# Eight units per table load on TensorE, with expert and column packed in one word

**Trace summary.** One profiled execution on the slowest core, in us unless ns is written; L12 is line 12 of the kernel. 1 busy time (PEld: TensorE's weight loads), 2 busy tenths in 40 slices (PEclk: granted clock), 3 DMA queues, 4 the chain that ended last, 5 costly groups with the idle time before them and its releaser, 6 DMA issues.

```text
span 601.8 us, 16646 instructions
## 1 busy us (share of the span) xinstructions
PE 473.5 (79%) x6007; PEld 415.6 (69%) x6007; DVE 443.5 (74%) x1179; ACT 381.6 (63%) x708; POOL 198.1 (33%) x296
## 2 busy tenths in 40 slices
PE   4997993357999999998955696710599999999964
PEld 2576670126999999998634476600499999999963
DVE  3799758994777777777579479699577777776743
ACT  1354777714787878775557566494177777777743
POOL 9200000017445784433310000000554387744330
PEclk9998996557999999998976597955599999999987
DMA  9953231231111110040220000013211111100019
GB/s 177 257 192 81 63 101 40 83 88 43 27 25 35 49 48 29 26 168 19 87 90 1 1 1 0 2 42 109 49 31 25 26 44 47 45 24 24 29 31 306
DMA packets 37665, 38.61 MB, mean 64 GB/s; under 512 B 5350, under 2 KB 28084, under 8 KB 37588
## 3 DMA queue, kind: packets, MB, share of 16 engines
q1 hardware_dynamic: 31796, 27.69, 16.1%
q0 software_dynamic: 5056, 9.76, 5.9%
q10 hardware_dynamic: 736, 0.11, 0.2%
HBM read 23.09 MB, written 12.09 MB: 58 GB/s over the span
## 4 chain that ended last, share of the span: by engine, by line
PE 64%; DVE 24%; ACT 5%; issue 3%; DMA 2%; SPq 0%; POOL 0%; DVEq 0%; POOLq 0%; ACTq 0%
PE bank L1522 9%; PE bank L1523 7%; PE bank L1524 7%; PE bank L1545 7%; PE bank L1541 7%; PE bank L1542 7%; PE bank L1602 3%; PE bank L1445 3%; PE bank L1537 2%; PE bank L1476 2%; DVE slab_b L1120 2%; DVE rows L1043 2%; DVE slab_c L970 2%; PE bank L1402 1%; DVE sums L988 1%
## 5 line engine op out<-in xcount | busy, mean ns | idle before, releaser
L706 ACT ACTIVATE slab_c<-bank 128x512 f32<-128x512 f32 x198 | 118.2, 597 | 100.0 <-PE bank L1524 96.0
L502 POOL DMA_INDIRECT land<-routed,inv x72 | 76.9, 1068 | 285.5 <-DVE inv L1137 231.4
L1522 PE MATMUL bank<-slab_b,w1hi 128*128 x792 | 146.5, 222 | 8.2 <-DVE slab_b L1191 5.5
L1524 PE MATMUL bank<-slab_b,w1lo 128*128 x792 | 146.6, 223 | 0.0
L1523 PE MATMUL bank<-slab_b,w1hi 128*128 x792 | 146.6, 223 | 0.0
L1196 DVE SCALAR_TENSOR_TENSOR slab_c<-slab_c 128x512 f16<-128x512 f32 x198 | 136.0, 687 | 5.4 <-issue 5.1
L713 ACT ACTIVATE slab_c<-slab_c 128x512 f16<-128x512 f32 x198 | 122.8, 621 | 0.0
L1205 DVE SCALAR_TENSOR_TENSOR slab_a<-bank,gates,slab_a 128x128 f32 x198 | 69.2, 349 | 61.7 <-PE bank L1545 60.8
L508 POOL DMA_INDIRECT expert_out<-slab_a,inv x72 | 85.0, 1180 | 87.7 <-DVE slab_a L1205 86.1
L1541 PE MATMUL bank<-w2hi,slab_c 128*128 x792 | 110.4, 220 | 0.0
L1542 PE MATMUL bank<-w2lo,slab_c 128*128 x792 | 110.3, 220 | 0.0
(11 more groups left out here) (267 smaller groups left out, 785.8 us busy)
## 6 DMA issues: line engine op xcount, KB each, us to landing
routed<-rows SPq DMA_DIRECT2D x8, 612.0 KB, 3.6
slab_c<-expert_out SPq DMA_DIRECT2D x8, 576.0 KB, 5.8
slab_b<-in_x_dram SPq DMA_DIRECT2D x8, 288.0 KB, 7.3
slab_a<-in_x_dram SPq DMA_DIRECT2D x4, 576.0 KB, 8.5
slab_d<-slab_c SPq DMA_DIRECT2D x32, 72.0 KB, 2.0
slab_d<-in_L_ffn_w_dram SPq DMA_DIRECT2D x1, 2048.0 KB, 8.4
out_dram<-slab_a SPq DMA_DIRECT2D x3, 576.0 KB, 2.9
land<-routed,inv POOLq DMA_INDIRECT x72, 2.7
```

The source lines that it names most:

```text
L502: pool.indirect_dma_start(land[:, i % LAND, :], None, routed[l], bass.IndirectOffsetOnAxis(ap=inv[:, i:i + 1], axis=0))\
L706: nc.scalar.activation(ring_h[:, u % 3, :], bank_h[u % 4][:], ACT.Gelu, scale=1.0 / (XS * WS_))\
L1522: mm(hv, hi[c], xhi, start=True, stop=False)
L1524: ins = mm(hv, lo[c], xhi, start=False, stop=True)
```

**Timings so far.**

| what | value |
|---|---|
| median of 3 runs | 603.74 us (603.67 to 604.54) |
| span of the profiled execution | 601.8 us |
| TensorE matmul busy | 473.5 us, 79% of the span |
| VectorE busy | 443.5 us, 74% |
| ScalarE busy | 381.6 us, 63% |
| GpSimd busy | 198.1 us, 33% |
| share of TensorE in the chain that ended last | 64% |
| mean granted TensorE clock | 0.874 |

**Task.**

```python
# t = t + ffn(layernorm(t)); E = 8 experts, D = 128, H = 512, TOP_K = 2
gate_logits = flat_x @ gate_w + gate_b
raw_weights = softmax(gate_logits)
top_w, top_idx = top_k(raw_weights, 2)
gate_output = (one_hot(top_idx, E) * top_w[..., None]).sum(axis=-2)
h = gelu(einsum('td,edh->teh', flat_x, w1) + b1, approximate=False)
expert_out = einsum('teh,ehd->ted', h, w2) + b2
combined = einsum('ted,te->td', expert_out, gate_output)
```

**Change tried.** The table for TensorE holds one word for each unit instead of two: (tile x 8 + expert) x 128. One load instruction takes the words of eight units instead of the two words of each of four. The expert's offset is the word AND 1023; the token column is the word shifted right by 10 and left by 8. On VectorE the two strided writes of the table become one multiply-and-add and one contiguous write, and the unit row that the later step uses has its own place.

```diff
+PACK = 8
+PACKED = 8 * P
...
-        unit_row = sb("unit_row", [1, 2, NU], F32)
-        tab_ex = sb("tab_ex", [1, 2 * NU], I32)
+        unit_row = sb("unit_row", [1, 4, NU], F32)
+        tab_ex = sb("tab_ex", [1, NU], I32)
...
+        def packed_values(engine, table, u):
+
+            n = min(PACK, NU - u)
+            _, values = nc.values_load_multi_w_load_instructions(
+                table[0:1, u:u + n], engines=[engine], min_val=0, max_val=(NT - 1) * PACKED + (E - 1) * P,
+                skip_runtime_bounds_check_because="the table's entries are clamped to this range")
+            out = []
+            for v in values:
+                ex = v & (PACKED - 1)
+                xo = (v >> 10) << 8
+                out.append((nc.s_assert_within(ex, 0, (E - 1) * P, skip_runtime_bounds_check_because=
+                                               "the table's entries are clamped to this range"),
+                            nc.s_assert_within(xo, 0, (NT - 1) * 2 * P, skip_runtime_bounds_check_because=
+                                               "the table's entries are clamped to this range")))
+            return out
...
-                TS(tab_ex[:, 0::2], unit_row[:, 1, :], float(P), None, ALU.mult).then_inc(table_ready, 1)
-                TS(tab_ex[:, 1::2], unit_row[:, 0, :], float(2 * P), None, ALU.mult).then_inc(table_ready, 1)
+                link(STT(out=unit_row[:, 2, :], in0=unit_row[:, 0, :], scalar=float(E), in1=unit_row[:, 1, :],
+                         op0=ALU.mult, op1=ALU.add))
+                TS(tab_ex[:], unit_row[:, 2, :], float(P), None, ALU.mult).then_inc(table_ready, 1)
                 TS(tab_ga[:, 1::2], unit_row[:, 0, :], float(P), None, ALU.mult).then_inc(table_ready, 1)
-                link(STT(out=unit_row[:, 1, :], in0=bank_unit[0:1, NU:2 * NU], scalar=float(E), in1=unit_row[:, 1, :],
+                link(STT(out=unit_row[:, 3, :], in0=bank_unit[0:1, NU:2 * NU], scalar=float(E), in1=unit_row[:, 1, :],
                          op0=ALU.mult, op1=ALU.add))
-                TS(tab_ga[:, 0::2], unit_row[:, 1, :], float(NT * E), None, ALU.min).then_inc(table_ready, 1)
+                TS(tab_ga[:, 0::2], unit_row[:, 3, :], float(NT * E), None, ALU.min).then_inc(table_ready, 1)
...
-                v.wait_ge(table_ready, 4 * (l + 1))
+                v.wait_ge(table_ready, 3 * (l + 1))
...
-                    for k, (e, x) in enumerate(zip(*table_values(ENG.PE, tab_ex, u, (NT - 1) * 2 * P, (E - 1) * P))):
+                    for k, (e, x) in enumerate(packed_values(ENG.PE, tab_ex, u)):
                         e_of[u + k], x_of[u + k] = e, x
...
-                pe.wait_ge(table_ready, 4 * (l + 1))
+                pe.wait_ge(table_ready, 3 * (l + 1))
...
-                        if (u + 3) % 4 == 0:
+                        if (u + 3) % PACK == 0:
                             units(u + 3)
```

**Estimate beforehand.** TensorE was taken to bound the expert stages: 24 loads saved at 0.15 us give 3.6 us, up to 4.8 with late units, against about 0.1 us a block on VectorE; some 3.8 us gained, 600.0 us, range 597.5 to 605.0.

**Outcome.** The edit hardly moved the run time (+0.33%).

| | before | after |
|---|---|---|
| median, all executions | 603.69 us (601.69 to 606.03, 16 runs) | 605.27 us (604.05 to 608.99, 16 runs) |
| ratio, with its 95% interval | 1 | 1.0033 (1.0018 to 1.0049) |
| profiled execution: span, mean granted clock | 601.8 us, 0.874 | 601.9 us, 0.895 |
| TensorE matmul busy | 473.5 us | 465.6 us |

What follows compares the result with a forecast made beforehand.

Steps and rivals of the forecast that it cites:

- TensorE sets the pace, and a load on its queue shows in the time: Expert stages: TensorE is busy 29.90 of 30 us, so what its own instruction stream loses goes straight into the time.
- A load shows by 0.15 us, hides 0.44 us, and eight words take as long as before: Table loads on TensorE's queue, 590 ns each: 24 fewer at 0.15 us visible each save 3.6 us.
- the late units, which turn no tile: Late units of the expert stages: a load shows some 0.2 us there, so up to 4.8 us may come back.
- Three register operations a unit are spread over the units and hidden: TensorE's unpacking of the table words: three register operations a unit, expected to be spread over the units and hidden.
- The operation more on VectorE, about 0.1 us a block: VectorE, ahead of the tables: one dependent operation more, costing about 0.1 us a block.
- The way to a slower time: Unpacking behind loads or per weight address: 0.4 us on each of 26 loads, 10.4 us, about 610.5 us; chance of slower 0.23.

Runs made afterwards that it cites:

- pack4: The changed kernel with four packed words to a load instead of eight, the unpacking kept: 604.33 us, 1.0021 (0.9995 to 1.0047) of the kernel before.

**Why the prediction was wrong.**

The prediction was 600.0 us, 3.8 us faster, and the kernel took 605.27 us, 2.0 us slower (1.1 to 3.0). **The main cause is that taking the words apart lengthened the gap behind each table load by at least as much as the halved number of loads saved.** The gap's median went from 0.14 us to 0.39 us. In sum the gaps came to 9.9 us, where they had been 8.3 us, the two expert stages started 0.27 and 0.42 us later, and 0.75 us were saved at unit 4 of each stage, where the earlier kernel had loaded again: 1.5 us together. In a second comparison the same change cost 3.5 us (606.99 against 603.53 us), and about 2 us of that stay unexplained.

**TensorE sets the pace, and a load on its queue shows in the time.** This was right. With the words made trivial, so that nothing had to be unpacked, the same 26 loads made the kernel 1.1% faster than before (0.9889, 0.9849 to 0.9928).

**A load shows by 0.15 us, hides 0.44 us, and eight words take as long as before.** The sizes were right: the load's median went from 590 to 592 ns, and its visible part before was 0.14 us. In the late units, which turn no tile, it was 0.14 us as well, and not some 0.2 us as expected. But the hidden part is no property of the load: what is hidden is 0.93 us of the chain from the load's begin to the next weight load, and that chain took 1.10 us.

**Three register operations a unit are spread over the units and hidden.** Here the prediction failed: it counted them at nothing, and behind each load they cost 0.25 us at the median. They are spread: two operations more stand ahead of each hidden layer, and one existing one grew from 74 to 114 ns. Ahead of seven units in eight they are hidden. The eighth comes right behind the load, and there the load and what follows it use up what the queue had in hand, 0.93 us of matmuls. From the load's begin to the next weight load it took 1.10 us before and 1.35 us after, at the median, and what goes beyond the matmuls in hand is idle time. The prediction gave the operations no price because they are spread; that holds only away from the loads, where matmuls are left in hand. With four packed words to a load, loads of 331 ns and the same unpacking, the gaps were 0.13 us and the units without a load had none: the unpacking costs only where it adds to a load. With the load put ahead of the output half, where two register operations follow it and not five, the changed kernel took 603.10 us instead of 606.99 us in the same comparison. That was less than the 6 to 9.5 us expected of this move, as the queue runs only 0.65 to 0.83 us ahead at that place.

In the traces 0.93 us of matmuls queued earlier run on under a load of 0.59 us. The matmuls right behind a load need its words and don't run under it: in the changed kernel the first weight load behind a load of eight words in the loop began no sooner than 1.33 us after that load did.

**The operation more on VectorE, about 0.1 us a block.** The 0.1 us was the author's estimate. VectorE's own part came to 0.01 and 0.18 us, about as forecast, but the start of a stage grew by 0.27 and 0.42 us. What was left out is that the first unit of a block unpacks with nothing queued, which is 0.26 and 0.24 us of it.

**The way to a slower time** that the prediction named, the unpacking in one go behind each load or anew for each address, is not how it came, but its effect was the right kind: work behind a load lengthens its gap. It was priced at 0.4 us a load; the gaps grew by 0.25 us.

One rival fell as the main cause. In the changed kernel TensorE stood still for 0.8 to 0.9 us near 264 us, while a 2 MB weight load was running and a transfer of its program came late. With that load cut in four spaced pieces the stall was gone, and the kernel was still slower than before (1.0052, 1.0029 to 1.0076). What the stall itself costs is too small to be read from these times.

**What to carry to other kernels.**

In these traces TensorE's queue hid work only up to the lead that it had at that place, 0.93 us ahead of a hidden layer and 0.65 to 0.83 us ahead of an output half: count what stands between two matmuls as one chain, load and register operations and waits together, and compare it with the lead there, not the average of a unit with the time of a unit. Halving the number of loads gains nothing if what comes right behind each load grows by as much as a saved load showed. Where a load can't be shortened, put it where the least follows it before the next matmul, and compare traces only over stretches with the same granted clock (one stretch of 30 us had 1.00 after and 0.94 before).

**What the runs showed of the hardware.**

- A table load on TensorE took 331 ns for four words (trace of pack4, median), 332 ns for three (trace after) and 590 ns for eight (trace before, median), so the load of four words was 0.26 us shorter.
- In the trace after, the added register operations are recorded at 36 ns (median) and the others ahead of a hidden layer at 51 to 127 ns, but they start 0.10 to 0.18 us apart (medians of the distances), so that two more and one longer one moved the next weight load by 0.25 us (medians of 1.10 and 1.35 us from a load's begin).
- The lead of TensorE's queue was the same each time: at the 24 loads in the loop of the changed kernel, the load began 0.93 us ahead of the start of the last matmul queued before it, whether the load took 332 or 592 ns.
- Transfers of 16 KB, read here as TensorE's program, came 6.3 to 6.7 us apart in the expert stages (the medians of the seven traces). Where the 2 MB load was running, two of them were 9.8 to 10.4 us apart in three traces, and TensorE stalled for 0.8 to 1.3 us; in one trace with 9.1 us there it stalled for 0.35 us, and with 8.7 us or less in the other three it did not.
